# Post-norm SSM and mixture of experts on one core: plain residual loads in the first two steps, and zero products and single chunks between the last turnings and gate products

### What does this kernel compute?

```python
decays = sigmoid(x @ Wd + bd); inj = x @ Wi + bi          # x: (2, 2048, 256)
h[t] = decays[t] * h[t-1] + inj[t]                        # scan over the 2048 tokens of each sequence
a = (h - mean(h)) * rsqrt(var(h) + eps) * gamma + beta + x
x = layernorm(x + a)
gate = x @ Wg.T + routing_bias                            # 8 experts, the best 4 of each token
weights = softmax(gate over the chosen 4)
out = swiglu(x, Ws1, Ws2, Ws3)                            # shared expert, H = 682
out = out + sum_e weights[e] * swiglu(x, W1[e], W2[e], W3[e])
x = layernorm(x + out)
```

### Which lines change?

In steps 0 and 1 SyncE's queue loads x plainly into the residual buffer, and GpSimd adds half of beta with one `tensor_tensor` of 128x1024; later steps keep the two DMAs. `fetch(0)`, the load of the shared expert's weights, stands behind the first of these additions. Ahead of the turnings of y of steps 5, 6 and 7, TensorE does 6 products of zeros of 512 columns. Of the chunks of the first shared block that were done in pairs after `states`, one now stands between `y_turned` and `gates`, the other after `states`.

```diff
--- before.py
+++ after.py
@@ -207,6 +207,7 @@
         passed = sem("passed")
         xT_loaded = [sem(f"xT_loaded{b}") for b in range(B)]
         x_loaded = [sem(f"x_loaded{b}") for b in range(B)]
+        first_x_loaded = [sem(f"first_x_loaded{b}") for b in range(B)]
         weights_loaded = sem("weights_loaded")
         bases_written = sem("bases_written")
         consts_ready = sem("consts_ready")
@@ -217,6 +218,7 @@
         table_loaded = sem("table_loaded")
         dve_steps = sem("dve_steps")
         u_filled = [sem(f"u_filled{b}") for b in range(B)]
+        residual_ready = sem("residual_ready")
         half_beta_ready = sem("half_beta_ready")
         shared_high_ready = sem("shared_high_ready")
         shared_low_ready = sem("shared_low_ready")
@@ -313,6 +315,7 @@
         wdi = sm[:, OW:SM].rearrange("p (m w k e) -> p m w k e", m=KD, w=2, k=KD)
         NCONST = 13
         WARM = 10
+        BRIDGE = 6
 
 
         steps = range(NSTEP)
@@ -464,9 +467,14 @@
                     sp.wait_ge(products_ready, 4 * (s - B) + 4)
                 sp.dma_start(xt[s % B], xT[:, :, tok(s):tok(s) + TT]).then_inc(xT_loaded[s % B], 16)
 
+            def load_residual(s):
+                sp.dma_start(u[s], x_tok[tok(s):tok(s) + TT, :].rearrange("(j p) d -> p j d", p=P))\
+                    .then_inc(first_x_loaded[s], 16)
+
             def fill_residual(s):
-                if s >= B:
-                    sp.wait_ge(first_normed, s - B + 1)
+                sp.wait_ge(first_normed, s - B + 1)
+                if s == B:
+                    sp.wait_ge(half_beta_ready, 1)
                 sp.dma_start(u[s % B], half_beta[:, :].unsqueeze(1).to_broadcast([P, JT, D]))\
                     .then_inc(u_filled[s % B], 16)
 
@@ -474,10 +482,9 @@
             load_wdi(1)
             sp.dma_start(sm[:, 0:OW], small[:, 0:OW]).then_inc(small_loaded, 16)
             load_turned(1)
+            load_residual(0)
             load_turned(2)
-            sp.wait_ge(half_beta_ready, 1)
-            fill_residual(0)
-            fill_residual(1)
+            load_residual(1)
             for s in steps:
                 if B <= s + 1 < NSTEP:
                     fill_residual(s + 1)
@@ -580,9 +587,15 @@
             def add_x(s):
 
                 b = s % B
-                pool.wait_ge(u_filled[b], 16 * (s // B) + 16)
+                pool.wait_ge(u_filled[b], 16 * (s // B))
                 pool.dma_start(u[b], x_tok[tok(s):tok(s) + TT, :].rearrange("(j p) d -> p j d", p=P),
                                accum_op=ALU.add).then_inc(x_loaded[b], 16)
+
+            def add_beta(s):
+
+                pool.wait_ge(first_x_loaded[s], 16)
+                pool.tensor_tensor(u[s], u[s], half_beta[:, :].unsqueeze(1).to_broadcast([P, JT, D]), ALU.add)\
+                    .then_inc(residual_ready, 1)
 
             def fetch(n):
 
@@ -606,10 +619,11 @@
                     t.wait()
                     t.add(pool.tensor_tensor(lo[:, full:m], stage[:, a + full:a + m], lo[:, full:m], ALU.subtract))
 
+            pool.tensor_scalar(half_beta[:, :], beta, 0.5, 1.0, ALU.mult, ALU.mult).then_inc(half_beta_ready, 1)
+            pool.wait_ge(half_beta_ready, 1)
+            add_beta(0)
             fetch(0)
-            pool.tensor_scalar(half_beta[:, :], beta, 0.5, 1.0, ALU.mult, ALU.mult).then_inc(half_beta_ready, 1)
-            add_x(0)
-            add_x(1)
+            add_beta(1)
             for s in steps:
                 rstd1(s)
                 if B <= s + 1 < NSTEP:
@@ -1001,9 +1015,12 @@
 
             def y_turned(s):
                 g0 = tok(s) // P
-                pe.wait_ge(y_ready, s + 1)
                 if s:
                     pe.wait_ge(logits_ready, s)
+                if s >= EARLY - 1:
+                    for _ in range(BRIDGE):
+                        pe.matmul(psC[:, 0, :], ones[:, :], zeros[:, 0:D].bitcast(F16), start=True, stop=True)
+                pe.wait_ge(y_ready, s + 1)
                 for k in range(KD):
                     for j in range(JT):
                         last = pe.transpose(psC[:, k, j * P:(j + 1) * P], y[:, g0 + j, k * P:(k + 1) * P], ident[:, :])
@@ -1149,15 +1166,16 @@
                     y_turned(s - 1)
                 if s + AHEAD < NSTEP:
                     products(s + AHEAD, [1])
+                if s == EARLY:
+                    pe.wait_ge(shared_low_ready, UP_PIECES)
+                if s >= EARLY:
+                    up(SH, 0, [2 * (s - EARLY)], slot=early_slot(0))
                 if s:
                     gates(s - 1)
                 if s + 1 < NSTEP:
                     states(s + 1)
-                if s == EARLY:
-                    pe.wait_ge(shared_low_ready, UP_PIECES)
-                    up(SH, 0, [0, 1], slot=early_slot(0))
-                if s == EARLY + 1:
-                    up(SH, 0, [2, 3], slot=early_slot(0))
+                if s >= EARLY:
+                    up(SH, 0, [2 * (s - EARLY) + 1], slot=early_slot(0))
             y_turned(NSTEP - 1)
             up(SH, 0, [4, 5], slot=early_slot(0))
             gates(NSTEP - 1)
@@ -1244,7 +1262,10 @@
                     scan(s + 1, 1)
                 dve.wait_ge(states_read, 2 * s + 2)
                 dve.wait_ge(rstd1_ready, s + 1)
-                dve.wait_ge(x_loaded[b], 16 * (s // B) + 16)
+                if s < B:
+                    dve.wait_ge(residual_ready, s + 1)
+                else:
+                    dve.wait_ge(x_loaded[b], 16 * (s // B))
                 for j in range(JT):
                     ins = dve.scalar_tensor_tensor(zr[b][:, j, :], zr[b][:, j, :], rs1[b][:, j:j + 1], u[b][:, j, :],
                                                    ALU.mult, ALU.add)
```

### What does the profiler show before the change?

One profiled execution on the slowest core, in us unless ns is written; L12 is line 12 of the kernel. 1 busy time (PEld: TensorE's weight loads), 2 busy tenths in 40 slices (PEclk: granted clock), 3 DMA queues, 4 the chain that ended last, 5 costly groups with the idle time before them and its releaser, 6 DMA issues.

```text
span 1009.2 us, 25758 instructions
## 1 busy us (share of the span) xinstructions
PE 980.3 (97%) x8234; PEld 819.0 (81%) x8234; DVE 568.9 (56%) x1450; ACT 515.1 (51%) x1289; POOL 541.2 (54%) x513
## 2 busy tenths in 40 slices
PE   9998989999999999999999999999999999999987
PEld 4566878888887888888788878788888887888865
DVE  3998877765454446444454435454455454444776
ACT  3675634544554454554455545444555554544556
POOL 4554056659333368338480016076888870885872
PEclk9997999999999999999999999999999999999999
DMA  7956133353533333532424213218864881785784
GB/s 249 265 131 172 23 91 116 110 176 96 168 91 94 99 95 85 178 102 61 144 52 140 58 43 124 59 49 186 125 96 80 127 118 48 120 134 83 96 160 110
DMA packets 169108, 114.93 MB, mean 114 GB/s; under 512 B 113628, under 2 KB 161247, under 8 KB 167904
## 3 DMA queue, kind: packets, MB, share of 16 engines
q0 software_dynamic: 30864, 59.42, 27.5%
q1 hardware_dynamic: 115888, 33.15, 15.7%
q10 hardware_dynamic: 22304, 21.76, 6.4%
HBM read 47.09 MB, written 43.12 MB: 89 GB/s over the span
## 4 chain that ended last, share of the span: by engine, by line
PE 81%; DVE 6%; POOL 4%; DMA 3%; issue 3%; ACT 2%; SPq 1%; ACTq 0%; DVEq 0%; POOLq 0%
PE psA L1034 51%; PE psB L1065 19%; PE psA L985 3%; POOL y_sum L732 3%; PE psB L1068 2%; PE psC L1016 2%; DVE g_lo L1455 1%; PE psA L1065 1%; DMA row_weights_tail<-rows_by_place 1%; DVE psC L1445 1%; DVE g_hi L1455 1%; PE psC L1009 1%; ACT sil L847 1%; PE psB L998 1%; DMA y_sum<-rows_by_place,place 1%
## 5 line engine op out<-in xcount | busy, mean ns | idle before, releaser
L847 ACT ACTIVATE sil<-psA 128x256 f32<-128x256 f32 (+1 forms) x474 | 181.6, 389 | 275.1 <-PE psA L1034 236.5
L732 POOL DMA_INDIRECT y_sum<-rows_by_place,place x128 | 199.6, 1559 | 83.3 <-issue 37.7
L1445 DVE SCALAR_TENSOR_TENSOR g<-psA,sil 128x256 f32<-128x256 f32 (+1 forms) x166 | 71.7, 433 | 298.9 <-ACT sil L847 298.7
L1034 PE MATMUL psA<-xb_odd,work 128*128 128x256 f16 x1980 | 221.1, 273 | 0.4 <-issue 0.4
L1034 PEld LDWEIGHTS psA<-xb_odd,work 128*128 128x128 f16 x1980 | 193.2, 98 | 23.9 <-issue 1.5
L1065 PE MATMUL psB<-work,g_hi 128*128 128x256 f16 x1260 | 211.4, 273 | 1.2 <-DVE g_lo L1455 0.7
L1034 PE MATMUL psA<-xb,work 128*128 128x256 f16 x1782 | 199.0, 273 | 2.6 <-issue 1.9
L1034 PEld LDWEIGHTS psA<-xb,work 128*128 128x128 f16 x1782 | 173.6, 98 | 24.7 <-issue 4.6
L1445 DVE SCALAR_TENSOR_TENSOR psC<-psA,sil 128x256 f32<-128x256 f32 (+3 forms) x308 | 136.1, 442 | 87.0 <-ACT sil L847 81.6
L1065 PE MATMUL psB<-work,g_lo 128*128 128x256 f16 x630 | 171.7, 273 | 0.0
L679 POOL DMA_INDIRECT rows_by_place<-y_rows,place x96 | 94.2, 981 | 136.2 <-DMA rows_by_place<-y_rows,place 122.0
(11 more groups left out here) (164 smaller groups left out, 955.0 us busy)
## 6 DMA issues: line engine op xcount, KB each, us to landing
stage<-wpack POOLq DMA_DIRECT2D x9, 2176.0 KB, 9.1
rows_by_place<-eb ACTq DMA_DIRECT2D x57, 256.0 KB
work<-half_beta SPq DMA_DIRECT2D x8, 512.0 KB, 5.0
work<-x_tok POOLq DMA_DIRECT2D x8, 512.0 KB, 5.9
work<-xT SPq DMA_DIRECT2D x7, 512.0 KB, 5.6
rows_by_place<-eb ACTq DMA_DIRECT2D x6, 384.0 KB
rows_by_place<-zeros SPq DMA_DIRECT2D x1, 2112.0 KB, 12.5
rows_by_place<-y_rows,place POOLq DMA_INDIRECT x128, 2.5
```

Of the source, the lines that this page charges most:

```text
L732: pool.indirect_dma_start(out=y_sum[:, n, :], out_offset=None, in_=xs, in_offset=bass.IndirectOffsetOnAxis(ap=place[:, k, n:n + 1], axis=0 ...
L847: act.activation(sil[r0:r0 + n, c % SLOTS, 0:T], psA[0:n, chunk_bank(c, T), 0:T], ACT.Silu, scale=1.0 / (XS * WS)).then_inc(silu_ready, 1)
L1034: last = pe.matmul(dst, W[:, ws, k, ci, :], xb[slot][:, KD * xs_ + k, 0:T], start=(k == 0 and n == 0), stop=(k == KD - 1 and n == 2))
L1445: dve.scalar_tensor_tensor(gated_rows(g, c, 0, n, T), src, 1.0 / (XS * WS), sil[r0:r0 + n, c % SLOTS, 0:T], ALU.mult, ALU.mult).then_inc(g ...
```

### What were the times without the change?

| what | value |
|---|---|
| time, median of 3 runs | 1014.43 us (1013.16 to 1016.39) |
| profiled execution: its own time / its span | 1010.98 us / 1009.2 us |
| TensorE busy | 980.3 us, 97% of the span |
| VectorE / ScalarE / GpSimd busy | 568.9 / 515.1 / 541.2 us |
| mean granted TensorE clock | 0.992 |

### What happened to the run time?

Run time stayed within half a per cent, down by 0.45%.

The changed kernel takes 1008.84 us (median of 19 runs, 1003.24 to 1015.34), the kernel before 1014.13 us beside it (19 runs, 1007.0 to 1017.27). The ratio is 0.9955 with a 95% interval of 0.9936 to 0.9975: faster by about 4.6 us, between 2.5 and 6.5.

What follows compares the result with a forecast made beforehand. TensorE, busy 97% of the span, was taken to set the time through its idle time and clock. Gains of 0.6 us (first steps) and 3.6 us (last turnings) sum to 4.2, giving 1010.2 us, 8 in 10 between 1006.8 and 1013.8.

Steps and rivals of the forecast that it cites:

- the last rows set the last steps: Last steps: chunk 2 ahead of the gate products brings y of step 7 at 99.9 instead of 103.32 us, gaining 3.6 us.
- What that gain hangs on: Last steps: y of step 6 stays at 92.96 us; ScalarE holds the last rows from 98.59 until 101.35 us.
- The zero products and the clock: Last turnings: six zero products, about 1.3 us, fill most of the first gap; clock stays up, 4.7 us only partly regained.
- The first steps, +0.6 us: Start: plain x loads save at most 1.24 us of TensorE's wait; with GpSimd's addition at about 2 us, 0.6 us counted.
- everything behind follows TensorE: After the last steps: everything hangs on TensorE and follows, so the 3.6 us gained there carries through.
- The slower outcome that the prediction allowed for: Late second x delays first pow some 3 us, gap before step 6's turning drops the clock: about 1018 us; slower 0.05.

### Why was the prediction right, and where it was not?

The forecast was 1010.2 us; the changed kernel took 1008.84 us against 1014.13, a ratio of 0.9955 (0.9936 to 0.9975). The main cause is the order of the chunks of the first shared block in the last steps: one chunk is now done while ScalarE copies the turned rows and one later, where a pair stood behind the turning of the states. This takes TensorE off the chain of waits there, and the traces show 3.2 us for it. From the end of the turning of the states of step 6 to the first down product, the part called the last steps here, it took 26.36 us before, 23.12 after the whole change, and 23.08 with the chunks moved and no zero products at all. In the two last traces the chain of waits runs through VectorE, GpSimd and ScalarE until the last rows y are written; before, it ran through TensorE. The times agree as far as they reach: with the chunks moved and the zero products put in, without the new first steps, the ratio was 0.995 (0.9925 to 0.9976); with the zero products alone 0.9996 (0.9971 to 1.002); with the chunks alone 0.9975 (0.9948 to 1.0002), which by itself would leave no gain open.

- **That the last rows set the last steps: right.** The prediction said that ScalarE wrote the rows of step 7 only behind the silu of chunk 2, though GpSimd's factor was there 2.8 us earlier (98.59 against 101.35), and that chunk 2 ahead of the gate products would undo this. In the trace after, ScalarE waits 0.57 us for the factor instead. TensorE turned those rows 21.76 us into the last steps before and 18.52 us after. Forecast was a gain of 3.6 us, measured 3.24.
- **What that gain hangs on: half seen.** The prediction took ScalarE's wait as the whole of it. With ScalarE's order alone changed, the rows came 1.8 us sooner and nothing was gained (26.23 us), since a pair of chunks at half clock (4.45 us instead of 2.78) brought TensorE to them 1.7 us late. With only chunk 2 moved it took 25.80 us. The other half is that TensorE must be on time for the rows of step 6: they are ready 11.4 us into the last steps and were turned at 13.90 before, because two chunks, a wait of 1.1 us for ScalarE's copy of the turned rows (the copy wait) and the half clock stood ahead of the turning, and at 11.42 after. That is 2.5 us of the 3.24; the rest comes behind those rows. One chunk, put into the copy wait, leaves TensorE 1.62 us early there.
- **The zero products and the clock: not shown as a cause.** The prediction had the zero products keep the clock up, and counted on the half clock of 4.7 us for a part of the gain. They do keep it up, together with the single chunks: the mean granted clock was 0.994 to 0.999 in each of the 31 runs of the two kernels that have both, against 0.986 to 0.999 in 12 runs with the chunks alone. But the one trace with the chunks alone had the clock fall (0.70 between 85 and 90 us, one chunk 2.77 us instead of 1.47), and the last steps took the same 23.08 us: the loss came out of a wait for VectorE's rows, of which 1.46 us was left. With the zero products alone the clock fell in the trace nonetheless, behind a gap of 0.67 and a copy wait of 1.11 us, and the 12 runs show no gain. What the zero products are worth beside the chunks stays open: the medians with and without them are 1009.09 and 1009.86 us, too close to tell apart, but that trace was taken at 0.997, and the three runs at 0.986 to 0.988 took 1014.75 to 1018.03 us. The Trainium skill, TensorE: Matmul & The Clock Gate, Part 1: The HAM clock gate, says that "the default state is throttled, and activity releases the throttle"; the trace before agrees (1.00 over the unbroken work from 60 to 80 us, 0.50 from 85 to 90 us behind idle times of 2.01 and 1.11 us).
- **The first steps, +0.6 us: not shown.** The prediction put the addition on GpSimd at 2 us; it took 2.35. It counted on the second x in time; that landed after 10.37 us, beside the stage load, which now starts at 12.16 instead of 7.32. The second addition waited for it, and the first pow (it makes a factor of the norm), which stands behind that addition in GpSimd's order, ran at 26.60 instead of 22.74; the first residual add followed at 27.73. The first addition was done by 12.22, so the order on GpSimd holds this add back and not its own data; the second addition behind the pow was not tried. The prediction also took the 25.02 of one trace as the yardstick, and that was an early execution. In six executions with the old first steps the add ran at 25.02, 25.31, 28.11, 28.20, 28.22 and 28.76, in two with the new ones at 27.73 and 27.99. The end of the turning of the states of step 6, at 81.60 us in the trace before, is on average at 85.2 in the six and 85.3 in the two. With the plain loads alone the ratio was 0.9979 (0.9956 to 1.0002), which no gain and up to 4.5 us both fit.
- **That everything behind follows TensorE: fits.** From the first down product to the end it is 901.2 us before and 901.7 us after; over all eight traces 898.6 to 903.8, a spread wider than the gain.
- **The slower outcome that the prediction allowed for** (late x and a fallen clock, 1018 us): the late x came in the trace and held the first pow up by 3.9 us, the clock stayed up at the gap of 1.62 us before the turning of step 6, and the median did not follow.

The sum was close, 4.2 us against a measured 4.6 (2.5 to 6.5), with one term right in size, one not shown, and the clock given a part in the gain that no run shows. What remains between 3.2 and 4.6 lies inside the interval.

### What carries over to other kernels?

When an engine has work to spare and another engine's result to wait for, put single pieces of it into the waits, and no more ahead of a deadline than fits: here one chunk instead of two before the turning of step 6, and the chunk that ScalarE's queue needs ahead of the gate products, gave 3.2 us. Before pricing a half clock, look whether TensorE is on the chain of waits there: with single chunks it was not, and a chunk that took 2.77 us instead of 1.47 cost nothing; with pairs it was, and a pair that took 4.45 us instead of 2.78 ate up, by estimate, a gain of 1.7 us. Filler that does nothing useful only delays an engine that is already late, as the zero products did ahead of the rows of step 6 when the chunks stayed in pairs. And do not price a start that hangs on DMA landings from one trace, nor a variant from one trace without a look at the times and clocks of its other runs: the same instructions ended almost 6 us apart.

### What did the runs show of the hardware?

- A late DMA costs more than its delay: in an execution where the first residual add ran 3.2 us later (28.20 against 25.02, the accumulating load taking 8.13 us instead of 5.85), TensorE's first idle time grew from 1.24 to 5.04 us, the clock fell, and the kernel was 5.8 us late by the last steps (87.43 against 81.60). This is a part of the spread of some 10 us between runs of one program; the 5 us spread behind the last steps (898.6 to 903.8) is another, whose cause was not looked for.
- VectorE's first scan took 3.06 us instead of 1.28 while GpSimd's addition of 128x1024 ran beside it (9.87 to 12.22 us). The Trainium skill, GPSIMD Engine Reference, section 1, Specifications, names SBUF interfaces shared with VectorE and contention where DVE has "two SBUF inputs"; the scan has two, and the trace agrees. Nothing waited for it here: the first turning of states was at 16.08 us, before at 16.15.
- The half clock set in at different points of the same program order: the turning of y behind the gap of 2.0 us took 1.07, 1.24, 1.27 and 1.94 us in different executions, and the pair of chunks behind it 4.70, 4.49, 3.38 and 4.79 us in those with pairs.
